# Attention on one core: query and key stacks written by SBUF-to-SBUF DMAs instead of spread matmuls and PSUM copies

### What does this kernel compute?

```python
qkv = hidden_states @ W_qkv + b_qkv
scores = jnp.einsum('bhqd,bhkd->bhqk', q, k) * HD ** -0.5
scores = scores + jnp.triu(jnp.full((s, s), -jnp.inf), k=1)
attn = jax.nn.softmax(scores, axis=-1)
out = jnp.einsum('bhqk,bhkd->bhqd', attn, v) @ W_dense + b_dense
```

### Which lines change?

The `spread` constant and the stack steps of TensorE and ScalarE go. The parts of a head's dimensions now lie side by side (row 4d + part instead of 16 part + d in each half), and SyncE writes each part by DMAs straight from the packed projections `pk` in SBUF: per batch 4 steps `stack` of 6 DMAs, each of 32 partitions. The rows that no DMA writes are set once per stage: zeros in both query stacks by GpSimd, zeros in both key stacks by VectorE, then the shift row's ones by two ScalarE activations over the whole key stacks, ahead of ScalarE's first other work in the stage. The front steps of the next batch get fixed slots, and the first batch's order of steps is changed.

```diff
-SHIFT_ROW = 3 * HD
+PARTS = 4
+SHIFT_ROW = PARTS - 1
...
-        self.spread = sb("spread", [P, 4, 4, P], F32R)
...
+FRONT_SLOTS = {("turn_x", 0): 0, ("turn_x", 1): 2, ("project", 0): 4, ("project", 1): 6, ("project", 2): 8,
+               ("project", 3): 10, ("stack", 0): 11, ("stack", 1): 12, ("stack", 2): 14, ("stack", 3): 15,
+               ("project_v", 0): 18, ("project_v", 1): 26}
...
-            steps += [step for i, step in enumerate(front) if slot == 1 + i * (NG * GROUP_UNITS - 3) // len(front)]
+            steps += [step for step in front if FRONT_SLOTS[step] == slot]
...
     steps, units = [], 0
-    for i, step in enumerate(front):
+    for step in front:
         steps.append(step)
-        g = units // GROUP_UNITS
-        last_stack = front.index(("stack_k", (g + 1) * k_group - 1))
-        if units < LEAD and last_stack < i:
-            steps.append(("rowmax", *divmod(units, GROUP_UNITS)))
-            units += 1
-            if units == GROUP_UNITS + 1:
-                steps.append(("shift", 0))
+        if step[0] == "project_v":
+            for _ in range(4):
+                steps.append(("rowmax", *divmod(units, GROUP_UNITS)))
+                units += 1
...
+            def move_stacks(m, par, t):
+
+                if isinstance(m, int) and m == 0 and t == 0:
+                    sp.wait_ge(q_blank, 1)
+                    sp.wait_ge(k_made, 1)
+                if t == 0:
+                    counts = []
+                    for tile in range(NPK - 2, NPK):
+                        bank, before = work_at(m, ("project", tile))
+                        count = before + 1
+                        counts.append((bank, count if isinstance(count, int) else sp.compute_val(count)))
+                    for bank, count in counts:
+                        wait_apart(sp, work_read[bank], count, k.made)
+                for stack, first, parts in ((q_stack[par], 0, (0, 0, 1)), (k_stack[par], 2, (0, 1, 0))):
+                    tiles = stack.shape[1] // 4
+                    for r, part in enumerate(parts):
+                        sp.dma_start(stack[r::PARTS, t::4, :].bitcast(F32),
+                                     pk[part][2 * HD * t:2 * HD * (t + 1), first:first + tiles, :].bitcast(F32)
+                                     ).then_inc(stack_in[t // 2], 16)
...
+            for par in range(2):
+                blank = nc.gpsimd.memset(q_stack[par][:].bitcast(F32), 0.0)
+            blank.then_inc(q_blank, 1)
...
-                    nc.scalar.activation(q_stack[par][:, i, :], work[bank][:], ACT.Copy).then_inc(work_read[bank], 1)
...
-                    nc.scalar.activation(k_stack[par][:, i, :], work[bank][:], ACT.Identity,
-                                         bias=k.stack_bias[:]).then_inc(work_read[bank], 1)
...
+            act.wait_ge(k_blank, 1)
+            for par in range(2):
+                last = nc.scalar.activation(k_stack[par][:], k_stack[par][:].bitcast(F32), ACT.Identity,
+                                            bias=k.stack_bias[:])
+            last.then_inc(k_made, 1)
...
+            for par in range(2):
+                blank = nc.vector.memset(k_stack[par][:].bitcast(F32), 0.0)
+            blank.then_inc(k_blank, 1)
...
-                    nc.tensor.matmul(bank[:], k.spread[:, kind, i % 4, :], pk[0][:, tile, :], start=True, stop=False)
-                    nc.tensor.matmul(bank[:], k.spread[:, kind + 1, i % 4, :], pk[1][:, tile, :], start=False,
-                                     stop=True).then_inc(stack_psum, 1)
...
             def stacks_ready(m, g):
 
-                last = use["stack_k", (g + 1) * k_group - 1]
-                for at in (last - 1, last):
-                    put_away(m, front_steps[at])
+                if g < 2:
+                    pe.wait_ge(stack_in[g], (m + 1) * (MOVES * 16))
```

More of the change, by code:

```diff
@@ L76, in build_constants @@
     made = ctx.enter_context(nc.semaphore("const_made"))
-    ident_ready = ctx.enter_context(nc.semaphore("ident_ready"))
-    zeroed = ctx.enter_context(nc.semaphore("spread_zeroed"))
-    copied = ctx.enter_context(nc.semaphore("spread_copied"))
     k.made = made
@@ L90, in _ @@
             nc.gpsimd.affine_select(out=k.ident[:], in_=k.ident[:], compare_op=ALU.not_equal, fill=1.0, base=0,
-                                    pattern=[[-1, P]], channel_multiplier=1).then_inc(ident_ready, 1)
+                                    pattern=[[-1, P]], channel_multiplier=1)
             nc.gpsimd.affine_select(out=k.key_mask[:], in_=k.key_mask[:], compare_op=ALU.is_ge, fill=MASKED, base=S - P,
@@ L100, in _ @@
                 pool.wait_ge(made, 2 + half)
[L102 to L113, removed]
 class RowNorm:
@@ L224, in attention_steps @@
         if has_next:
-            steps += [step for i, step in enumerate(front) if slot == 1 + i * (NG * GROUP_UNITS - 3) // len(front)]
+            steps += [step for step in front if FRONT_SLOTS[step] == slot]
     return steps
 def first_steps(front):
-    k_group = sum(step[0] == "stack_k" for step in front) // NG
     steps, units = [], 0
-    for i, step in enumerate(front):
+    for step in front:
         steps.append(step)
-        g = units // GROUP_UNITS
-        last_stack = front.index(("stack_k", (g + 1) * k_group - 1))
-        if units < LEAD and last_stack < i:
-            steps.append(("rowmax", *divmod(units, GROUP_UNITS)))
-            units += 1
-            if units == GROUP_UNITS + 1:
-                steps.append(("shift", 0))
+        if step[0] == "project_v":
+            for _ in range(4):
+                steps.append(("rowmax", *divmod(units, GROUP_UNITS)))
+                units += 1
     for unit in range(units, LEAD):
@@ L264, in attention_phase @@
     VN = NKV
-    q_group, k_group = QS // NG, KS // NG
     front_steps = [("turn_x", c) for c in range(HC)] + [("project", u) for u in range(NPK)]
[L268 to L273, removed]
+    front_steps += [("stack", t) for t in range(4)] + [("project_v", i) for i in range(VP)]
+    use = {step: i for i, step in enumerate(s for s in front_steps if s[0] != "stack")}
     per_bank = [(len(use) + 1) // 2, len(use) // 2]
+    MOVES = 2 * (PARTS - 1) * 2
     misc_uses = NG + HC + TT // 2
@@ L338, in attention_phase @@
         pk_hi = sem("pk_hi")
-        stack_psum = sem("stack_psum")
+        q_blank = sem("q_blank")
+        k_blank = sem("k_blank")
+        k_made = sem("k_made")
+        stack_in = [sem("stack_in0"), sem("stack_in1")]
         v_psum = sem("v_psum")
@@ L427, in move_shift @@
                                  shift[j:j + 1, :].bitcast(F32)).then_inc(shift_in, 16)
+            def move_stacks(m, par, t):
[16 more added lines that the diff above has]
+                                     ).then_inc(stack_in[t // 2], 16)
+            for t in range(4):
+                move_stacks(0, 0, t)
             move_shift(0, 0, 0)
@@ L443, in body @@
                         move_shift(m, g, par if step[1] < NG else 1 - par)
+                    if step[0] == "stack":
+                        move_stacks(n + 1, 1 - par, step[1])
                     if step[0] == "store":
@@ L520, in front @@
                         nc.scalar.activation(pk[0][:, i, :], work[bank][:], ACT.Copy).then_inc(pk_hi, 1)
-                if what == "stack_q":
-                    act.wait_ge(stack_psum, m * (QS + KS) + (stack_number[step] + 1))
-                    nc.scalar.activation(q_stack[par][:, i, :], work[bank][:], ACT.Copy).then_inc(work_read[bank], 1)
-                if what == "stack_k":
-                    act.wait_ge(stack_psum, m * (QS + KS) + (stack_number[step] + 1))
-                    nc.scalar.activation(k_stack[par][:, i, :], work[bank][:], ACT.Identity,
-                                         bias=k.stack_bias[:]).then_inc(work_read[bank], 1)
             def shift_rows(m, g):
@@ L566, in _ @@
                         act.wait_ge(b_pk_loaded, 8 * 16)
-                if step == ("stack_q", 0):
+                if step == ("project_v", 0):
                     split_others()
```

### What did one profiled run look like?

One profiled execution on the slowest core, in us unless ns is written; L12 is line 12 of the kernel. 1 busy time (PEld: TensorE's weight loads), 2 busy tenths in 40 slices (PEclk: granted clock), 3 DMA queues, 4 the chain that ended last, 5 costly groups with the idle time before them and its releaser, 6 DMA issues. The chain is left out here.

```text
span 2157.0 us, 36380 instructions
## 1 busy us (share of the span) xinstructions
PE 1973.8 (92%) x11890; PEld 1412.4 (65%) x11890; DVE 1233.8 (57%) x3725; ACT 963.0 (45%) x1667; POOL 504.3 (23%) x644
## 2 busy tenths in 40 slices
PE   7999898997599997699989899769999999999998
PEld 4566555654488886455555555457888778778886
DVE  5677675773588988466766667345434334243332
ACT  4676565663333333266656566424233232332322
POOL 0222221222033333012211112112222222222222
PEclk9999999997799999789999999779999999999999
DMA  1010011000300101100000010032000000000000
GB/s 44 21 31 12 22 31 32 31 21 21 107 30 30 58 29 40 33 24 18 22 32 31 32 31 21 20 119 63 30 1 30 11 20 30 2 30 10 11 20 10
DMA packets 74954, 65.36 MB, mean 30 GB/s; under 512 B 11536, under 2 KB 73248, under 8 KB 74784
## 3 DMA queue, kind: packets, MB, share of 16 engines
q1 hardware_dynamic: 74784, 63.09, 9.2%
HBM read 45.76 MB, written 16.78 MB: 29 GB/s over the span
## 5 line engine op out<-in xcount | busy, mean ns | idle before, releaser
L636 DVE CUSTOM_DVE_ANT_0 a_masked<-a_s,key_mask 128x512 bf16<-128x512 f32 (+3 forms) x1024 | 460.3, 485 | 177.2 <-PE a_s L794 173.9
L551 ACT ACTIVATE a_probs<-a_t 128x512 f32<-128x512 f32 x640 | 365.1, 593 | 137.0 <-PE a_t L806 132.2
L458 POOL TENSOR_SCALAR_AFFINE_SELECT a_probs<-a_probs 128x256 f32<-128x256 f32 (+1 forms) x384 | 175.1, 489 | 803.1 <-ACT a_probs L551 803.1
L794 PE MATMUL a_s<-a_k_stack,a_q_stack 64*128 64x512 f32 (+3 forms) x1024 | 323.1, 384 | 11.2 <-DVE a_row_max L636 9.2
L806 PE MATMUL a_t<-a_q_stack,a_k_stack 64*128 64x512 f32 (+3 forms) x1024 | 301.1, 374 | 34.3 <-issue 23.6
L1421 POOL TENSOR_TENSOR f_hT_lo<-f_hidden,f_hT_hi 128x512 fp32r<-128x512 f32 x144 | 186.0, 1291 | 537.5 <-ACT f_hT_hi L1466 537.5
L806 PEld LDWEIGHTS a_t<-a_q_stack,a_k_stack 64*128 64x128 f32 x1024 | 166.1, 192 | 166.6 <-issue 114.5
L1555 DVE TENSOR_TENSOR f_silu<-f_silu,f_comb_bank 128x512 f32<-128x512 f32 x128 | 88.0, 688 | 320.7 <-PE f_comb_bank L1660 320.3
L1466 ACT ACTIVATE f_hT_hi<-f_hidden 128x512 fp32r<-128x512 f32 x144 | 91.1, 633 | 375.9 <-DVE f_hidden L1561 295.4
L794 PEld LDWEIGHTS a_s<-a_k_stack,a_q_stack 64*128 64x128 f32 x1024 | 168.4, 194 | 44.6 <-DVE a_row_max L636 25.7
L822 PE MATMUL a_o<-a_probs,a_v_ones 128*32 128x512 f32 (+3 forms) x2048 | 177.9, 495 | 4.3 <-POOL a_probs L458 4.3
(11 more groups left out here) (194 smaller groups left out, 3955.6 us busy)
## 6 DMA issues: line engine op xcount, KB each, us to landing
stream<-a_normed SPq DMA_DIRECT2D x16, 512.0 KB, 2.8
f_x_in<-stream SPq DMA_DIRECT2D x16, 512.0 KB, 4.2
f_x_res<-stream SPq DMA_DIRECT2D x16, 512.0 KB, 3.9
a_x_in<-_attn_hidden_states_dram SPq DMA_DIRECT2D x8, 512.0 KB, 4.6
a_q_stack<-a_shift SPq DMA_DIRECT2D x256, 2.0 KB, 1.7
a_x_res<-_attn_hidden_states_dram SPq DMA_DIRECT2D x8, 512.0 KB, 4.2
stream<-f_normed SPq DMA_DIRECT2D x8, 512.0 KB, 2.9
a_x_in<-stream SPq DMA_DIRECT2D x8, 512.0 KB, 4.9
```

The costliest lines, as they stand in the source:

```text
L458: return nc.gpsimd.affine_select(out=blocks, in_=blocks, compare_op=ALU.is_ge, fill=0.0, base=0, pattern=[[0, count], [1, P]], channel_mul ...
L551: nc.scalar.activation(probs[g % 2][:, pair, unit, :], t_bank[u % 2][:], ACT.Exp, scale=SCALE).then_inc(exp_done, 1)
L636: last = nc.vector.tensor_tensor_reduce(masked[u % 2][:, col:col + keys], s_bank[u % 2][:, col:col + keys], k.key_mask[:, S - keys:], 1.0, ...
L794: last = nc.tensor.matmul(s_bank[u % 2][:, col:col + keys], q[:, qt * P:(qt + 1) * P], key[:, 0:keys], start=i == 0, stop=True, skip_group ...
```

### How long did it take before?

| what | value |
|---|---|
| time, median of 3 runs (lowest, highest) | 2154.08 us (2153.17, 2158.71) |
| span of the profiled execution | 2157.0 us |
| TensorE busy, whole span | 1973.8 us (92%) |
| VectorE busy, whole span | 1233.8 us (57%) |
| ScalarE busy, whole span | 963.0 us (45%) |
| VectorE row maxima (L636), both attention stages | 460.3 us busy, 640 units |
| ScalarE exponentials (L551), both attention stages | 365.1 us busy, 640 units |
| first attention stage, roughly | 0 to 530 us |
| second attention stage, roughly | 880 to 1410 us |
| DMA queue of the program | 63.09 MB, 9.2% of 16 engines |

### Faster or slower?

Slower: a run takes 3.3% more time than it did.

The changed kernel takes 2222.9 us (median of 4 runs, 2218.47 to 2230.12) against 2153.62 us before (4 runs): a ratio of 1.0332, 95% interval 1.03 to 1.0363. It is slower by 69 us.

The account below looks back on a forecast made before the run. The prediction took TensorE to bound the attention stages, with VectorE the next limit in slots losing a pair. It summed 2154 - 55 + 3 = 2102 us and predicted 2100 us, range 2050 to 2138.

Parts of the forecast that it names:

- The first step: Attention stages: TensorE, busy 58.48 of 60 us, sets the pace; 196 steady pairs at 0.45 us put at most 88 us on its path.
- The step that failed: Steady slots with a stack step: fall from 1.10 to about 0.85 us, VectorE limiting next; 196 x 0.28 = 55 us won.
- The relief of ScalarE: Stack copies gone from ScalarE: about 10 us a batch, off the path, giving its exponentials a little room.
- The stage starts: Memsets, two activations of at most 5.5 us each and DMA waits, against removed stack steps and constants: 3 us lost in all.
- The way to the other side: Slow 32-partition stack DMAs hold shift rows; TensorE stalls some 5 us every batch, clock falls: about 2175 us; chance of slower 0.09.

### Why was the prediction wrong?

The forecast was 2100 us, 54 us faster; measured were 2222.9 us against 2153.62, 69 us slower.

**The main cause.** The work that the change takes from TensorE, 196 pairs of matmuls in the steady slots (129 us of it at full clock), bought no time, so that nothing paid for what the change adds: 31 us at the two stage starts and 34 us from the new order of the next batch's preparing steps (transposes, projections, stacks) in the 40 slots; the remaining 4 us or so are not assigned. The saving was taken back by TensorE's clock. In six batches of the first attention stage the granted clock was 0.95 before and 0.83 after, about 36 us against 132 us at 1.2 GHz. The test: with these steps back in their old slots the kernel took 2189.3 us, and with 196 pairs of unused matmuls added to that, 2167.27 us. The added work raised the clock of the same stretches from 0.84 and 0.82 to 0.95 and 0.93 and made the kernel 22 us faster. An estimate for stage one shows the size: 366 us at 0.84 are worth 307 us at full clock, 365 us at 0.95 before were worth 347. Of the 63 us of matmuls taken out (96 pairs of 0.66 us) the clock took back 40, and more idle time (33 us in place of 22) another 11; the rest is not accounted for.

**The first step, that TensorE sets the pace, and that the pairs hold it for 0.45 us each.** The number of pairs was right, the 0.45 was not: from the start of a pair to TensorE's next instruction the trace before shows 0.66 us (median), so that the most that could be won was 129 us and not 88, which makes the miss larger. The inference was wrong too. Busy for 58.48 of 60 us reads as a bound, but part of that busy time was the work that kept the clock at 2.4 GHz.

**The step that failed: a slot in which a pair goes falls from 1.10 to about 0.85 us, 55 us in all.** (From 1.10 to 0.85 is 0.25 and not the 0.28 of the sum; that would be 49 us and changes little.) The limit by VectorE named there is real, but it did not act as a shorter, steady slot. With two score banks TensorE catches up with VectorE and awaits the row maxima: in six batches of stage one 26 times, 11.6 us, in the changed kernel, against 10 times, 3.0 us, before; with the old slots 46 times, 19.8 us, without the pairs and 3 times, 1.0 us, with them. With the old slots and without the pairs such waits are the largest part of TensorE's idle time in the 4 us ahead of 21 of the clock's 35 falls in both stages; in stage two of the changed kernel waits for ScalarE's exponentials stand there as often. In one batch of the kernel with the old slots and no pairs three such waits of 0.4 us stood within 3.1 us; the granted clock was 1.00 in the 4 us in which the first two fell and 0.79 and 0.78 in the next eight. The Trainium skill, "TensorE: Matmul & The Clock Gate", section "A second HAM failure mode: psum-queue depth-cycling", tells of a kernel whose TensorE idled briefly between groups of matmuls, often enough that its clock went back and forth between the half and the full rate; the trace agrees, with 0.57 and 1.00 in neighbouring rows of 4 us. I took a slot's length as the longest of its engines' shares at a fixed clock and won 55 us by it. Measured, taking the pairs out cost 22 us in the old slots, and won 3 to 5 us (within what the runs scatter) in the new ones.

**The relief of ScalarE, put at nothing.** It is worth something, together with the stacks' way by DMA (the two were not parted): with TensorE's old work and old slots, but no stack copies on ScalarE, the steady and last batches took 22 us less than the old kernel's (9.2, 2.5 and 10.6 us by the traces: 365.2 to 356.0, 357.2 to 354.7, 281.2 to 270.6). It showed only with the pairs and the old slots together; with the pairs and the new slots stage one took 377 us.

**The stage starts, put at 3 us lost in all: 31 us.** The duration of the activations was bounded rightly (at most 5.5 us each, 3.7 measured). What the sum missed is the chain: VectorE's memsets until 16.6 us, two activations, and only then the first input copy, at 23.8 instead of 9.7 us; and then 12 DMAs, issued one after another at about 0.65 us, before the first row scores, which waited 7.3 us for them. With the blanks on GpSimd and only the first batch's activation ahead, the kernel took 2207.22 us, 16 us less. I also counted the stack steps that go as a gain at the start. None shows: from the first row score to the second input load it took 15.8 us before (27.8 to 43.6) and 16.4 us after (49.5 to 65.9).

**The new slots of the preparing steps, not in the sum at all: 34 us.** I read the table of slots as order only. The first transposes moved from slot 1 to slot 0, and the last slots of a batch, now without preparing steps, run faster, while SyncE issues the next input only after the shift rows of slot 33, and it takes 4.7 us to land: TensorE idled 3.5 and 4.6 us at the two borders looked at. With the transposes in slots 2 and 3 the kernel took 2202.45 us. The rest of the 34 came with the other steps' slots; which of them costs what was not taken apart (the trace of the changed kernel shows waits of up to 1.3 us before the second transposes of the attention output, 6.6 us in six batches of stage one against 1.6 us before, and with the input transposes late TensorE idles up to 1.1 us before the first projection).

**The way to the other side, 2175 us by slow stack DMAs that hold the shift rows.** The outcome resembles it, stalls and a fallen clock, but the slow DMAs were not the cause. The new DMAs of 128 KB landed in 2.6 to 2.9 us (median). TensorE did wait for shift rows in the changed kernel (us, times):

```profile
  PE a_t L809: 14.2, 11
```

But these waits went with the missing pairs, not with the DMAs: with the pairs put back in the old slots they were 0.4 and 0.5 us in the two stretches of six batches, with the same DMAs on the same queue, and this kernel's steady batches were shorter than the old kernel's.

What stays open: whether the short waits as such lower the clock or the smaller amount of work around them, since the pairs remove both at once; how much of the fall in clock could be had back by moving the steps of TensorE so that its idle moments come together elsewhere, and whether the 22 us of the ScalarE relief belong to ScalarE or to the banks that come free sooner.

### What carries over to other kernels?

Before work is taken off a TensorE that is nearly always busy, ask what it will wait for instead. Here the next limit was close and the banks between the two engines only two deep; the result was many short waits and a clock that fell with them, and in the old slots the kernel was 22 us slower for having less to do. A cheap test tells it: put the removed matmuls back with nothing reading them. If the time does not rise, taking them out bought nothing; if it falls, taking them out cost time. Steps at the start of a stage, and loads on an in-order queue that a shorter tail of the loop now overtakes, have to be priced by their chain and not by their sum.

### What did the runs show of the hardware?

- Unused matmuls made a kernel faster: 2189.3 us without, 2167.27 us with 196 pairs of 512 columns, at a granted clock of 0.84 and 0.82 without and 0.95 and 0.93 with them.
- Waits of TensorE of only 0.4 us, two of them in 4 us of which it was busy for 3.12, stood ahead of 8 us at a granted clock of 0.79 and 0.78. None of the waits there was longer than 0.43 us.
- A pair of matmuls of 512 columns over 128 partitions, set between score matmuls over 64 partitions, held TensorE for 0.66 us at full clock (median from the start of the first to the start of what followed). Matmuls of the same shape in a long row, those of the projections, started about 0.24 us apart in the same trace.
- SyncE spent 0.61 to 0.64 us (medians) on issuing each DMA of 128 KB from 32 partitions of SBUF to 32 others, and 0.38 us on the input load of 512 KB from DRAM; 24 of the first kind in a batch are 15 us of its queue.
